# Linear attention: a triangular inverse built by doubling 32-wide and 64-wide blocks, in place of a factored solve by block powers

## The chip, the cores and the metric

The kernel runs on one core of a Trainium2 chip. The metric is the device time of one execution in microseconds. The engines are TensorE (PE in the profile), VectorE (DVE), ScalarE (ACT), GpSimd (POOL) and the DMA queues. Each engine takes its instructions in the order in which they were written and waits at a semaphore until the work it needs is done; an engine that waits also holds up everything queued behind the waiting instruction.

## The reference, cut to what matters

Two layers run after each other: attention and experts, then linear attention ("gated delta rule") and routed experts. The change lies in the linear attention alone, which takes 8 batches of 256 tokens with 6 heads. Its recurrence is, per token:

```
def _step(S, xs):
    qt, kt, vt, gt, bt = xs
    S = S * jnp.exp(gt)[..., None, None]
    pred = jnp.einsum('bhk,bhkv->bhv', kt, S)
    delta = (vt - pred) * bt[..., None]
    S = S + jnp.einsum('bhk,bhv->bhkv', kt, delta)
    return (S, jnp.einsum('bhk,bhkv->bhv', qt, S))
```

The kernel does it for 128 tokens at a time. Within such a half the deltas of all tokens solve a triangular system: with A the strictly lower 128x128 matrix of decayed key products, (I + A) delta = right side. The right side holds the values and, for the second half, the keys. There are 12 such matrices for a batch ("units": 6 heads by 2 halves).

## The kernel before, in words

The function `batches` is a software pipeline over t = 0 to 9. In pass t it works on four batches at once, each in another stage: c = t+1 (projection, convolution, norms), m = t (scores, decays, the matrix A and its small diagonal inverses), s = t-1 (the solve, state and output), d = t-2 (gate, output projection). `run(b, f, ...)` issues f if batch b exists. Each engine has its own list of such calls, written out by hand, and that list is its order. So seven passes (t = 1 to 7) have the batches m and s, and the passes 1 to 6 have c as well.

What matters in a pass, by engine:

- PE: `scores` (L2134, three pairs of heads into two PSUM banks, so the second and third pair wait for DVE's `products`), `job` (L1339, projection for c), `turn_keys`, `turn_values`, `turn_low` (transposes), the solve of s, `new_state` (L2244), `known` (L2261), `outputs` (L2277), `project_out` (L2299), `all_norms` (L2116, the sums of squares for c), `gates` (L2175).
- DVE: `products` (L1717), `convolve` (L1358, 18 steps for c), `fold_odd` (L1734) and `shuffles` (L1743), `scan` (L1701, 6), `column_product` and `column_sum` (L1753, L1761: the 16x16 diagonal inverses, 15 dependent columns), `off_diagonal` (L1725), `second_values` (L1791), `mean_square` (L1803), `add_out` (L1808), `keys` (L1621).
- ACT: copies out of PSUM, `fold_even` (L1974, must be done before `fold_odd`), `norm_roots` (L1918, L1924, after `all_norms`), `scan_starts` (L1984), `squares` (L2022, before `mean_square`), `gate_silu` (L1912).

The solve of s before: D is the block diagonal of the sixteen-wide inverses (`tdT`), L the part of A off it (`low`). `n_product` makes N = D L, its transpose, and N squared: 36 products of 128x128 (L2208). Then `solve_blocks` applies D, and `step` 0 to 3 apply (I - N) and three times N squared, each as 24 products of 128x64 weights with 64 or 96 columns (L2216), with a DVE addition (L1775) for each half-set of steps 1 to 3. POOL and DVE write `tdT` (L1627).

## Time and profile before

| | us |
|---|---|
| median of 3 runs | 1380.96 (1378.22 to 1382.22) |
| the profiled execution | 1384.09, its span 1382.5 |
| PE busy | 1207.8 (87% of the span) |
| DVE busy | 881.8 (64%) |
| ACT busy | 612.7 (44%) |
| POOL busy | 94.7 (7%) |

The busy shares are over all layers. The linear attention's passes lie between 880 and 1282 us. One pass in the steady state takes 45.5 us. A row of the timeline gives the start of a group of like instructions, its length, engine, line, operation, output and inputs, shape, count, and in brackets the idle time of the engine just before it with what ended it. The last of a row of PE's overlaps the next row's start by some 0.07 us, so the time that a group takes from PE is the distance of the starts. A float32 product stands in the trace as two records ("x48" is 24 products).

### The profile page before, as it was taken

Reading aid. Unit: us, or ns where it says so; the run is one execution under the profiler, and the core shown is the slowest. Engines: PE = TensorE matmul, PEld = TensorE weight load, DVE = VectorE, ACT = ScalarE, POOL = GpSimd, SP = SyncE. Lnnn points to the kernel's source line nnn. Section 1 sums busy time; section 2 is a strip of 40 time slices with the busy share of each in tenths; the row PEclk is TensorE's granted clock in tenths of the full one; section 3 lists DMA queues with packets and bytes.
Section 4 is the critical chain, followed back from the end, with each engine's and each line's share of the span. In section 5 each row is a group of like instructions: output and inputs, shape, how many; then the busy total and the mean of one; then the engine's idle time right before and its main releaser. Section 6 shows DMA issues by size and latency. Waiting matters only on the chain. (4 is left out here: it accounts for less than half of the span.)

```text
span 1382.5 us, 24134 instructions
## 1 busy us (share of the span) xinstructions
PE 1207.8 (87%) x8826; PEld 1027.0 (74%) x8826; DVE 881.8 (64%) x2593; ACT 612.7 (44%) x1559; POOL 94.7 (7%) x103
## 2 busy tenths in 40 slices
PE   4999999899999974999899997279999999898478
PEld 3888789788878873888788897257777777677255
DVE  3767376375737656666567565688778887775423
ACT  3635454353444433434343432455675557444211
POOL 1000000000000001000000001110222022211000
PEclk9999999999999976999999996669999999999689
DMA  8010000000000020000000001100000000000322
GB/s 277 1 62 1 1 1 1 0 0 0 0 1 1 1 85 0 1 1 0 3 1 0 1 1 48 53 9 20 27 27 2 27 28 27 2 2 2 99 71 98
DMA packets 25722, 33.96 MB, mean 25 GB/s; under 512 B 4781, under 2 KB 21005, under 8 KB 25613
## 3 DMA queue, kind: packets, MB, share of 16 engines
q1 hardware_dynamic: 25612, 32.52, 7.2%
q8 instruction: 67, 1.10, 0.3%
q14 instruction: 43, 0.34, 0.1%
HBM read 30.34 MB, written 2.17 MB: 24 GB/s over the span
## 5 line engine op out<-in xcount | busy, mean ns | idle before, releaser
L986 PE MATMUL b_ps<-ln_high,b_high 128*128 128x512 f32 x256 | 102.2, 399 | 26.1 <-PEq L61 20.9
L333 DVE TENSOR_REDUCE a_negmax<-a_ps 128x1 f32<-128x128 f32 x128 | 37.2, 291 | 115.5 <-PE a_ps L514 106.9
L986 PE MATMUL b_ps<-ln_high,b_low 128*128 128x512 f32 x256 | 101.9, 398 | 0.0
L986 PE MATMUL b_ps<-ln_low,b_high 128*128 128x512 f32 x256 | 101.8, 398 | 0.0
L889 DVE TENSOR_TENSOR gate_up_raw<-gate_up_raw,b_ps 128x512 f32<-128x512 f32 x64 | 43.2, 686 | 91.7 <-PE b_ps L986 59.6
L553 PE MATMUL a_ps<-a_wo_high,a_oT 128*128 128x256 f32 x512 | 94.9, 284 | 2.0 <-DVE a_oT L359 2.0
L1013 PE MATMUL b_ps<-b_wd_high,b_mid 128*128 128x256 f32 x512 | 96.4, 283 | 0.0
L945 ACT ACTIVATE gate_up_raw<-b_ps 128x512 f32<-128x512 f32 x64 | 37.5, 598 | 121.0 <-PE b_ps L986 120.9
L477 PE MATMUL a_ps<-ln_high,a_w_high 128*128 128x512 f32 x160 | 69.1, 432 | 15.5 <-PEq L61 15.5
L553 PEld LDWEIGHTS a_ps<-a_wo_high,a_oT 128*128 128x128 f32 x512 | 79.7, 189 | 2.9 <-DVE a_oT L359 2.9
L1013 PEld LDWEIGHTS b_ps<-b_wd_high,b_mid 128*128 128x128 f32 x512 | 80.7, 189 | 0.6
L986 PEld LDWEIGHTS b_ps<-ln_high,b_high 128*128 128x128 f32 x256 | 49.3, 193 | 37.1 <-issue 27.3
L514 PE MATMUL a_ps<-a_kT,a_qT 128*128 128x256 f32 x256 | 76.5, 381 | 0.0
L428 ACT ACTIVATE a_probs<-a_ps,a_negmax 128x128 f32<-128x128 f32 x128 | 46.9, 366 | 64.2 <-DVE a_negmax L335 64.2
L1358 DVE SCALAR_TENSOR_TENSOR c_chan<-c_ps,c_taps,c_chan 128x255 f32<-128x255 f32 x144 | 68.0, 475 | 9.5 <-ACT c_chan L1347 8.0
L1013 PE MATMUL b_ps<-b_wd_low,b_mid 128*128 128x256 f32 x256 | 72.1, 282 | 0.0
L553 PE MATMUL a_ps<-a_wo_low,a_oT 128*128 128x256 f32 x256 | 71.9, 281 | 0.0
L414 ACT COPY a_qT<-a_ps 128x512 f32<-128x512 f32 x64 | 37.5, 586 | 70.8 <-PE a_ps L477 70.7
L344 DVE COPY a_pT<-a_ps 128x384 f32<-128x384 f32 x128 | 64.7, 547 | 0.0
L477 PE MATMUL a_ps<-ln_high,a_w_low 128*128 128x512 f32 x160 | 63.7, 398 | 0.0
L477 PE MATMUL a_ps<-ln_low,a_w_high 128*128 128x512 f32 x160 | 63.2, 395 | 0.0
L441 ACT CAST a_oT<-a_ps 128x512 fp32r<-128x512 f32 x64 | 37.5, 585 | 55.9 <-PE a_ps L537 55.9
(356 smaller groups left out, 3118.1 us busy)
## 6 DMA issues: line engine op xcount, KB each, us to landing
d_slots<-in_D_packed SPq DMA_DIRECT2D x16, 433.0 KB, 4.7
c_a_all<-a_scratch SPq DMA_DIRECT2D x8, 768.0 KB, 3.7
x<-in_hidden SPq DMA_DIRECT2D x4, 512.0 KB, 10.6
a_raw<-in_A_q SPq DMA_DIRECT2D x4, 512.0 KB, 8.6
gate_up_raw<-in_A_o SPq DMA_DIRECT2D x1, 2048.0 KB, 13.9
gate_up_raw<-in_B_g SPq DMA_DIRECT2D x1, 2048.0 KB, 12.1
gate_up_raw<-in_B_u SPq DMA_DIRECT2D x1, 2048.0 KB, 8.4
b_wd<-in_B_d SPq DMA_DIRECT2D x1, 2048.0 KB, 9.3
```

Of the source, the lines that this page charges most:

```text
L344: nc.vector.tensor_copy(pT[:, h % 2, b, :], ps[:, PTB[b], 0:QW]).then_inc(pT_copied, 1)
L414: nc.scalar.copy(dst, ps[:, PROJ[job % 2], :]).then_inc(proj_taken, 1)
L428: nc.scalar.activation(probs[:, h % 2, b, 0:P], ps[:, SC[b], 0:P], ACT.Exp, bias=negmax[:, h % 2, 2 * b:2 * b + 1], accum_out=rowsum[:, h ...
L441: nc.scalar.copy(oT[:, 0, h % HALF, :], ps[:, OTB[h % 2], :]).then_inc(oT_copied, 1)
L477: mm = nc.tensor.matmul(ps[:, PROJ[job % 2], :], wpart, xpart, start=(j == 0), stop=(j == len(passes) - 1))
L514: nc.tensor.matmul(ps[:, SC[b], P:QW], q[:, chunk(b, 1)], k[:, 2 * b * P:(2 * b + 2) * P], start=False, stop=True, skip_group_check=True). ...
L553: mm = nc.tensor.matmul(ps[:, PROJ[t % 2], 0:HID], opart, wpart, start=(k == 0 and j == 0), stop=(k == HALF - 1 and j == len(passes) - 1))
L889: nc.vector.tensor_tensor(product[:, m, :], silu[:, m, :], ps[:, UP[m], :], ALU.mult).then_inc(product_ready, 1)
L945: nc.scalar.activation(silu[:, m, :], ps[:, GATE[m], :], ACT.Silu).then_inc(silu_ready, 1)
L986: mm = nc.tensor.matmul(ps[:, bank, :], wpart, xpart, start=(j == 0), stop=(j == len(passes) - 1))
L1013: mm = nc.tensor.matmul(ps[:, DOWN[q % 3], at:at + HID], midpart, wpart, start=(j == 0), stop=(j == len(passes) - 1))
L1358: self.nc.vector.scalar_tensor_tensor(self.chan[0:m, j, k:], self.place(j)[:, 0:SEQ - k], self.taps[0:m, j, TAPS - 1 - k:TAPS - k], self.c ...
```

## The change: what it does

The inverse of I + A is now built whole, by doubling: two diagonal inverses X and Y with the block B between them give the inverse of the block of twice the size, whose corner is -Y B X. `seeds` (DVE) spreads the sixteen-wide inverses into 32-wide fields and transposes them. `pair_part` and `pair_inverses` make the 32-wide inverses of all four quarters (and their transposes), `quarter_part` and `quarter_inverses` the 64-wide ones, `half_part` and `corner` the last corner. The products up to 64-wide blocks are 32x32 weights with 32 columns at four places of the array, 48 + 48 + 36 + 24 + 36 = 192 of them; the last 24 have 64x64 weights and 64 columns. `solve` applies the whole inverse once, as 24 products. In between, ACT copies parts out of PSUM (`copy_part16`, `copy_part32`, `copy_part64`, `place_corner`) and puts blocks in their place (`place_second`, `place_first`, `place_off`), and DVE subtracts (`join_pairs`). POOL's part (`inverses`) and DVE's `step` are gone. The calls of the other stages are written in another order on PE, ACT and DVE, and the PSUM banks are dealt out anew.

The core of the diff (the new products in full, the lists as their changed parts):

```diff
-                def step(b, k, s):
-
-                    dve.wait_ge(S["step_ready"], at("step_ready", b, 2 * k + s + 1))
-                    w = WIDTHS[s]
-                    dve.wait_ge(S["z_copied"], at("z_copied", b, s + 1))
-                    nc.vector.tensor_tensor(y[:, s, 0:w], z[:, s, 0:w], ps[:, SET_BANKS[s], 0:w], ALU.add
-                                            ).then_inc(S["step_done"], 1)
+                def join_pairs(b):
+
+                    dve.wait_ge(S["a_done"], at("a_done", b, 1))
+                    if b >= 1:
+                        dve.wait_ge(S["half_copied"], at("half_copied", b - 1, 2))
+                    nc.vector.tensor_tensor(flat(inv32T[:]), flat(inv16T[:]), ps[:, INV32_BANKS[0], 0:WIDE32],
+                                            ALU.subtract).then_inc(S["pair_ready"], 1)
+                    dve.wait_ge(S["a_done"], at("a_done", b, 2))
+                    nc.vector.tensor_tensor(flat(inv32[0:96]), flat(inv16[0:96]), ps[0:96, INV32_BANKS[1], 0:WIDE32],
+                                            ALU.subtract).then_inc(S["pair_ready"], 1)
...
+                def place_off(b):
+
+                    act.wait_ge(S["b_done"], at("b_done", b, 1))
...
+                    nc.scalar.mul(secondT[QUARTERS[2], :, 2 * SUB:], between(QUARTERS[2]), -1.0
+                                  ).then_inc(S["half_copied"], 1)
+                    nc.scalar.mul(firstT[QUARTERS[0], :, 2 * SUB:], between(QUARTERS[0]), -1.0)
+                    nc.scalar.mul(first[QUARTERS[1], :, 0:2 * SUB], between(QUARTERS[1]), -1.0
+                                  ).then_inc(S["half_copied"], 1)
...
+                def pair_part(b):
+
+                    pe.wait_ge(S["seed_ready"], at("seed_ready", b, 1))
...
+                    for u in range(UNITS):
+                        for q, rows in enumerate(QUARTERS):
+                            mm = nc.tensor.matmul(ps[rows, PART16_BANK, cols32(u)], low[rows, b % 2, u, rows],
+                                                  inv16T[rows, u, :], start=True, stop=True)
+                    mm.then_inc(S["pa_ready"], 1)
+
+                def pair_inverses(b):
+
+                    pe.wait_ge(S["seed_ready"], at("seed_ready", b, 2))
+                    pe.wait_ge(S["pa_copied"], at("pa_copied", b, 1))
...
+                def quarter_part(b):
+
+                    pe.wait_ge(S["pair_ready"], at("pair_ready", b, 1))
...
+                def quarter_inverses(b):
+
+                    pe.wait_ge(S["pair_ready"], at("pair_ready", b, 2))
+                    pe.wait_ge(S["pb_copied"], at("pb_copied", b, 1))
...
+                def solve(b, s):
...
+                    pe.wait_ge(S["inverse_done"], at("inverse_done", b, 2))
+                    src = right[:, b % 2, s]
+                    for h, half, cols in rights(s):
+                        for rows, inverse in zip(HALF_ROWS, (firstT, secondT)):
+                            mm = nc.tensor.matmul(ps[rows, SET_BANKS[s], cols], inverse[:, h * HALVES + half, :],
+                                                  src[:, cols], start=True, stop=True)
+                    mm.then_inc(S["y_ready"], 1)
...
                     c, m, s, d = t + 1, t, t - 1, t - 2
+                    run(m, scores, 0)
                     run(c, job, 0)
                     run(c, job, 1)
-                    run(m, scores, 0)
-                    run(s, n_product, 0)
-                    run(s, n_product, 1)
-                    run(s, n_product, 2)
+                    run(s, pair_part)
                     run(m, scores, 2)
-                    run(s, n_product, 3)
+                    run(m, turn_values, 0)
+                    run(m, turn_values, 1)
+                    run(s, pair_inverses)
...
+                    run(s, quarter_part)
                     run(d, turn_out, 0)
                     run(d, turn_out, 1)
...
                     run(m, scores, 4)
-                    for q in range(PAIRS + 2, 3 * PAIRS):
-                        run(s, n_product, q)
-                    run(s, solve_blocks, 0)
-                    run(s, solve_blocks, 1)
+                    run(s, quarter_inverses)
+                    run(s, half_part)
                     run(c, job, 2)
                     run(c, job, 3)
+                    run(s, corner)
                     run(m, turn_keys)
```

Three places in the instruction lists (the change has its own line numbers, some 30 to 70 higher; names: `c_square` holds the squares that `all_norms` sums, `c_kq` the normalised queries and keys that `scores` needs, `cb_osq` the squares of the output, `cb_ms` their mean). First PE, the end of pass 2 before, from the first `outputs` on (L2261 is `known`, L2299 the second half of `project_out`, whose first half stands further up):

```order
L2277 MATMUL c_ps<-cb_y,cb_aq 64x64 x11
L2116 MATMUL c_ps<-c_square,c_head_ones 128x256 [waits c_l_ready,c_square_ready] x3
L2261 MATMUL c_ps<-c_state,cb_wkT 128x256 [waits c_wkT_copied,c_state_copied]
L2263 MATMUL c_ps<-c_state,cb_wkT 128x128
L2299 MATMUL c_ps<-c_wo,first_xnT 128x256 [waits c_oT_copied]
L2299 MATMUL c_ps<-c_wo,first_xnT 128x256 x2
L2271 MATMUL c_ps<-c_state,cb_kqg 128x256
L2271 MATMUL c_ps<-c_state,cb_kqg 128x128
L2277 MATMUL c_ps<-cb_x,cb_aq 64x64 [waits c_x1_ready]
L2277 MATMUL c_ps<-cb_x,cb_aq 64x64 x11
L2175 MATMUL c_ps<-c_wgate,all_xnT 128x384 [waits c_l_ready]
L2175 MATMUL c_ps<-c_wgate,all_xnT 128x384
```

And with the change, from the second `outputs` (L2342) to the first product of the new solve:

```order
L2342 MATMUL c_ps<-cb_x,cb_aq 64x64 x11
L2146 MATMUL c_ps<-c_square,c_head_ones 128x256 [waits c_l_ready,c_square_ready] x3
L2207 MATMUL c_ps<-c_wgate,all_xnT 128x384 [waits c_l_ready]
L2207 MATMUL c_ps<-c_wgate,all_xnT 128x384
L2207 MATMUL c_ps<-c_wgate,all_xnT 128x384 [waits c_l_ready]
L2207 MATMUL c_ps<-c_wgate,all_xnT 128x384
L2164 MATMUL c_ps<-c_kq 128x256 [waits c_kq_vector,c_kq_pool]
L2164 MATMUL c_ps<-c_kq 128x256 x3
L1341 MATMUL c_ps<-all_xnT,c_win 128x256 [waits c_out_added,c_conv_step]
L1341 MATMUL c_ps<-all_xnT,c_win 128x256 x3
L2228 MATMUL c_ps<-cb_inv16T,cb_low 32x32 [waits c_conv_step,c_l_ready,c_seed_ready]
```

The norms (L2116, now L2146) stood ahead of `known` and now stand behind both `project_out` calls and the second `outputs`; the first `project_out`, which waits for the twelfth convolution step, stood ahead of them too; and the scores of the next pass stand ahead of the projections of the next pass, not behind. Second DVE, the end of a pass before, from the first `mean_square` (L1803) to the second:

```order
L1803 TENSOR_REDUCE cb_ms<-cb_osq 128x6 [waits c_o_done,c_osq_ready]
L1761 TENSOR_REDUCE c_inv<-cb_prod 128x12 [waits c_inv_step]
L1358 SCALAR_TENSOR_TENSOR c_chan<-c_ps,c_taps,c_chan 128x254 [waits c_conv_step]
L1753 TENSOR_TENSOR cb_prod<-c_inv,c_urep 128x12x15 [waits c_inv_step]
L1808 TENSOR_TENSOR x<-x,c_ps 128x512 [waits c_out_ready]
L1761 TENSOR_REDUCE c_inv<-cb_prod 128x12 [waits c_inv_step]
L1621 TENSOR_TENSOR c_kq<-c_chan,cb_rnorm 128x256 [waits c_kT_ready,c_rnorm_ready]
L1621 TENSOR_TENSOR c_kq<-c_chan,cb_rnorm 64x256 [waits c_kT_ready,c_rnorm_ready]
L1753 TENSOR_TENSOR cb_prod<-c_inv,c_urep 128x192 [waits c_inv_step]
L1358 SCALAR_TENSOR_TENSOR c_chan<-c_ps,c_taps,c_chan 128x253 [waits c_conv_step]
L1761 TENSOR_REDUCE c_inv<-cb_prod 128x12 [waits c_inv_step]
L1803 TENSOR_REDUCE cb_ms<-cb_osq 128x6 [waits c_o_done,c_osq_ready]
```

And with the change, from the last row ahead of the second `mean_square` (L1810) on:

```order
L1760 TENSOR_REDUCE c_inv<-cb_prod 128x12 [waits c_inv_step]
L1810 TENSOR_REDUCE cb_ms<-cb_osq 128x6 [waits c_o_done,c_osq_ready]
L1754 TENSOR_TENSOR cb_prod<-c_inv,c_urep 128x12x13 [waits c_inv_step]
L1360 SCALAR_TENSOR_TENSOR c_chan<-c_ps,c_taps,c_chan 128x255 [waits c_tap_ready]
L1760 TENSOR_REDUCE c_inv<-cb_prod 128x12 [waits c_inv_step]
L1815 TENSOR_TENSOR x<-x,c_ps 128x512 [waits c_out_ready]
L1754 TENSOR_TENSOR cb_prod<-c_inv,c_urep 128x12x14 [waits c_inv_step]
L1360 SCALAR_TENSOR_TENSOR c_chan<-c_ps,c_taps,c_chan 128x254 [waits c_conv_step]
L1760 TENSOR_REDUCE c_inv<-cb_prod 128x12 [waits c_inv_step]
L1628 TENSOR_TENSOR c_kq<-c_chan,cb_rnorm 128x256 [waits c_kT_ready,c_rnorm_ready]
L1628 TENSOR_TENSOR c_kq<-c_chan,cb_rnorm 64x256 [waits c_kT_ready,c_rnorm_ready]
```

The second `mean_square` stood behind `keys` (L1621) and now stands ahead of it, with two columns, `add_out` and two convolution steps between. Third ACT, between the copies of the solve and `fold_even` (`cb_diag`), before:

```order
L1964 ACTIVATE cb_nN<-c_ps 128x512 [waits c_n_ready]
L2039 COPY first_xnT<-c_ps 128x384 [waits c_oT_ready] x2
L1964 ACTIVATE cb_nN<-c_ps 128x512 [waits c_n_ready] x2
L1974 ACTIVATE cb_diag<-cb_aq,c_even_neg 32x192 [waits c_folded,c_aq_ready]
L1974 ACTIVATE cb_diag<-cb_aq,c_even_neg 32x192 x3
L1365 ACTIVATE c_chan<-c_chan 128x256 [waits c_conv_step] x2
```

And with the change:

```order
L2071 COPY first_xnT<-c_ps 128x384 [waits c_oT_ready] x2
L1984 ACTIVATE cb_secondT<-c_ps 32x12x32 [waits c_b_done]
L1986 ACTIVATE cb_firstT<-c_ps 32x12x32
L1987 ACTIVATE cb_first<-c_ps 32x12x32
L2011 ACTIVATE cb_diag<-cb_aq,c_even_neg 32x192 [waits c_folded,c_aq_ready]
L2011 ACTIVATE cb_diag<-cb_aq,c_even_neg 32x192 x3
L1367 ACTIVATE c_chan<-c_chan 128x256 [waits c_conv_step] x2
```

`fold_even` stood behind the sixth of nine copies and now stands behind `place_off`, which waits for the last 32-wide product.

## Rows read from the trace of the kernel before

**Rows 1.** One pass: length, busy PE, PEld, DVE, ACT, POOL, granted clock, DMA share, GB/s.

```profile
1065.23:1110.76 45.53, 42.46 (x477) 34.82 (x476) 36.97 (x115) 27.83 (x71) 8.80 (x9) 1.00 0.06 21
```

**Rows 2.** Timeline of PE, the start of the solve in passes 1, 7 and 8.

```profile
928.11 5.49 PE L2208 MATMUL c_ps<-cb_tdT,cb_low 128*128 128x128 f32 x24 [0.26 <-DVE cb_tdT L1627]
...
1203.75 4.36 PE L2208 MATMUL c_ps<-cb_tdT,cb_low 128*128 128x128 f32 x24 [2.21 <-ACT cb_gate L1912]
...
1242.73 2.92 PE L2208 MATMUL c_ps<-cb_tdT,cb_low 128*128 128x128 f32 x24 [1.58 <-ACT cb_gate L1912]
```

**Rows 3.** Timeline of PE within one pass: narrow and wide products.

```profile
1084.92 0.87 PE L2157 MATMUL c_ps<-ident,c_chan 128*128 128x128 f32 x6
1085.72 1.91 PE L2216 MATMUL c_ps<-cb_z,cb_n2T 128*64 128x64 f32 x48
...
1100.38 0.92 PE L2277 MATMUL c_ps<-cb_y,cb_aq 128*64 128x64 f32 x24
1101.23 1.56 PE L2116 MATMUL c_ps<-c_square,c_head_ones 128*128 128x256 f32 x6
...
1103.57 1.56 PE L2299 MATMUL c_ps<-c_wo,first_xnT 128*128 128x256 f32 x6
...
1106.57 2.85 PE L2175 MATMUL c_ps<-c_wgate,all_xnT 128*128 128x384 f32 x8
1109.25 1.89 PE L1339 MATMUL c_ps<-all_xnT,c_win 128*128 128x256 f32 x8
```

**Rows 4.** Timeline of ACT: copies, `fold_even` and the chain behind the norms.

```profile
1072.75 0.86 ACT L2039 COPY first_xnT<-c_ps 128x384 f32<-128x384 f32 x2
...
1076.45 1.83 ACT L1974 ACTIVATE cb_diag<-cb_aq,c_even_neg 32x192 f32<-32x192 f32 x4
...
1103.52 0.66 ACT L1918 ACTIVATE cb_rnorm<-c_ps 128x256 f32<-128x256 f32 x2
...
1105.34 1.27 ACT L1984 ACTIVATE cb_start_at<-ident,c_beta 128x128 f32<-128x128 f32 x4
1106.68 0.49 ACT L2022 ACTIVATE cb_osq<-c_ps 128x384 f32<-128x384 f32 x1
```

**Rows 5.** Timeline of DVE within the same pass.

```profile
1078.31 1.69 DVE L1734 SCALAR_TENSOR_TENSOR cb_diag<-cb_aq,c_odd_neg,cb_diag 32x192 f32<-32x192 f32 x4 [2.09 <-ACT cb_diag L1974]
...
1097.73 0.48 DVE L1358 SCALAR_TENSOR_TENSOR c_chan<-c_ps,c_taps,c_chan 128x253 f32<-128x253 f32 x1
1098.12 0.65 DVE L1775 TENSOR_TENSOR cb_y<-cb_z,c_ps 128x480 f32<-128x480 f32 x1
...
1099.57 0.42 DVE L1780 TENSOR_TENSOR c_state<-c_ps,c_own 128x256 f32<-128x256 f32 x1
...
1103.68 0.49 DVE L1791 TENSOR_TENSOR cb_x<-cb_y,c_ps 128x320 f32<-128x320 f32 x1 [1.86 <-PE c_ps L2263]
...
1105.19 0.54 DVE L1803 TENSOR_REDUCE cb_ms<-cb_osq 128x6 f32<-128x384 f32 x1
...
1107.66 0.86 DVE L1621 TENSOR_TENSOR c_kq<-c_chan,cb_rnorm 128x256 f32<-128x256 f32 x2
...
1109.62 0.54 DVE L1803 TENSOR_REDUCE cb_ms<-cb_osq 128x6 f32<-128x384 f32 x1
```

**Rows 6.** Short stretches: length, PE busy (records), granted clock, DMA share, GB/s.

```profile
851.00:855.07 4.07, 4.07 (x20) 0.50 0.00 0
...
972.00:974.00 2.00, 1.12 (x9) 1.00 0.00 0
...
976.00:978.00 2.00, 2.00 (x11) 0.50 0.00 0
```

**Rows 7.** Timeline of PE in pass 0, at half clock, and scores of pass 4 at full.

```profile
897.95 2.08 PE L2134 MATMUL c_ps<-c_kq 32*128 32x256 f32 x8 [2.68 <-DVE cb_aq L1717]
899.96 3.48 PE L1339 MATMUL c_ps<-all_xnT,c_win 128*128 128x256 f32 x8
...
1070.00 1.13 PE L2134 MATMUL c_ps<-c_kq 32*128 32x256 f32 x8
```

More of the change, by code:

```diff
@@ L2065, in _ @@
                         n.copy(act, ps, 2)
-                    run(s, copy_n, PAIRS + 1)
-                    run(s, copy_n, PAIRS + 2)
+                    run(s, place_off)
                     run(m, fold_even)
@@ L2212, in multiply @@
-                def multiply(s, mat, src, signal, kept=False, onto=False):
-                    for i, (h, half, cols) in enumerate(rights(s)):
-                        for rows in HALF_ROWS:
-                            mm = nc.tensor.matmul(ps[rows, SET_BANKS[s], cols], mat[:, h * HALVES + half, rows],
-                                                  src[:, cols], start=not onto and (i == 0 or not kept), stop=not kept,
-                                                  skip_group_check=kept or onto)
-                    mm.then_inc(S[signal], 1)
@@ new lines, in half_part @@
+                def half_part(b):
+                    upper, lower = HALF_ROWS
+                    if b == 0:
+                        pe.wait_ge(S["cleared"], at("cleared", 0, 1))
+                    pe.wait_ge(S["half_copied"], at("half_copied", b, 1))
+                    for i, us in enumerate(UNIT_SETS):
+                        for u in range(us.start, us.stop):
+                            mm = nc.tensor.matmul(ps[upper, PART64_BANKS[i], cols64(u)], low[lower, b % 2, u, upper],
+                                                  secondT[lower, u, :], start=True, stop=True)
+                        mm.then_inc(S["pc_ready"], 1)
@@ new lines, in corner @@
+                def corner(b):
+                    upper = HALF_ROWS[0]
+                    pe.wait_ge(S["half_copied"], at("half_copied", b, 2))
+                    for i, us in enumerate(UNIT_SETS):
+                        pe.wait_ge(S["pc_copied"], at("pc_copied", b, i + 1))
+                        for u in range(us.start, us.stop):
+                            mm = nc.tensor.matmul(ps[upper, INV128_BANKS[i], cols64(u)], first[upper, u, :],
+                                                  part64[upper, u, :], start=True, stop=True)
+                        mm.then_inc(S["c_done"], 1)
@@ L2266, in outputs @@
                 def outputs(b, half):
-                    if not half and b + 1 < BATCH:
-                        pe.wait_ge(S["v_ready"], at("v_ready", b + 1, 1))
                     if half:
```

297 lines of the change are left out of this document (148 added, 149 removed).

## The prediction

> **What bounds the kernel now.** I first read the busy time of one pass, then the timelines of PE, DVE and ACT over the same pass. The pass takes 45.53 us, in which PE is busy 42.46, DVE 36.97 and ACT 27.83 at a clock share of 1.00 [rows 1]. So PE is nearly full: 3.07 us of idle time, in short waits. DVE idles 8.6 us. Both are in one ring: each pass starts with work that the last one's end has released, and it is the ring that a new order can lengthen even if every engine has less to do. The solve starts at 928.11 (pass 1), 1203.75 (pass 7) and 1242.73 (pass 8) [rows 2], so the six passes with all four batches take 275.64 us, 45.94 each, and pass 7 takes 38.98. The sum below is made against the profiled execution, 1384.09 us, which is 3.1 above the median of 1380.96.
>
> **What goes and what comes, in busy time.** On PE 36 products of 128x128 go: 24 records took 2.92 us [rows 2], 2.85 without the overlap, so 72 take 8.6. And four of the five rounds of 24 narrower products go, 1.84 each [rows 3], 7.4 in all; the fifth stays as `solve`. New are 192 products of 32x32. The trace has none. The nearest rows are the 64-wide groups: 12 products of 64 columns (24 records) took 0.85 us, from 1100.38 to 1101.23, 71 ns each; 24 products, half of them with 96 columns, took 1.84, which leaves 83 ns for one of 96 [rows 3]. Half as many columns again cost only 12 ns, so by the same slope 32 columns cost 59 ns. I take 59. Bounds: 35 ns (half of 71, if all of it scaled with the columns) and 118 (59 at half clock). That is 11.3 us for 192, and some 2.4 for the 24 last ones, at twice 50 since they all lie at one place of the array. PE: 42.5 - 16.0 + 13.7 = 40.2 us. DVE loses six additions of 0.57 and one spread, and gains two subtractions, a spread and a transpose of 384 columns at about 0.5 to 1.0 each; it ends near 35. ACT swaps eleven copies for fourteen smaller ones. POOL loses its two spreads, for which the second group of products waited; nothing in the ring waits for POOL otherwise but the second half of `keys`' work, which it has done before DVE. So busy time alone says a little faster.
>
> The Trainium skill ("TensorEngine Tiling", the section on performance considerations, instruction overhead) speaks against such small products: about 60 cycles of overhead for each, so that few columns save nothing. By it a record would cost 25 ns at full clock, a product 50, an estimate from that page. The rows show 35 ns a record at 64 columns, so the trace says more, not less; the forecast would be 1.7 us a pass lower by the page's figure.
>
> **The ring after the change, step by step.** I follow one full pass from the start of `pair_part` to the next. Times are distances of starts from the rows.
>
> A. PE, 15.0 us. `pair_part` 48 products 2.8; `scores` 1.06 (a row of 1.13 less the overlap) [rows 7]; `turn_values` 0.80 [rows 3]; `pair_inverses` 84 products 5.0; `quarter_part` 24, 1.4; `turn_out` 0.7 (six transposes, as `turn_values`); `scores` 1.06; `quarter_inverses` 36, 2.1. PE doesn't wait here: ACT's copy of 0.38 [rows 4] lies under scores, DVE's two subtractions under `quarter_part` and `turn_out`. But DVE waits at each subtraction, since it has only 1.2 us of `products` and three convolution steps to do between.
>
> B. ACT, 3.2 us. `place_off` needs the last of those products: three copies, 0.4 to 0.5 each, then `fold_even` 1.83 [rows 4]. Before, `fold_even` waited for no product of the solve as late as this. DVE stands at `fold_odd` and has had nothing to do since its last `products`, four us.
>
> C. DVE, 18.3 us, from `fold_odd` to the twelfth convolution step. Before, the same work ran from 1078.31 to the end of a row at 1097.73, 19.9 us, with 0.5 of waits and five additions (0.57 each, 2.85) that go; `keep_state` (0.5) and `second_values` (0.6) come in, and some 0.6 since columns stand beside each other with no other work between [rows 5]. PE meanwhile runs dry three times: before `corner` (ACT is in `fold_even` and the silus), before `turn_solved_keys` (ACT stands at the silu that needs the ninth convolution step) and before `project_out`.
>
> D. PE, 4.4 us. `project_out` shares its bank with the projections of c, so it needs the twelfth convolution step: two halves of 1.40; then the second `outputs`, 1.6 (1103.57 to 1106.57 is one half and this) [rows 3].
>
> E. Norms, 4.7 us. `all_norms` now comes behind this. Two of its products 1.0, a handoff; ACT's logarithms and exponentials 1.82 (1103.52 to 1105.34), `scan_starts` 1.34, and the `squares` of the second output 0.49 [rows 4]. Before, the norms ran ahead of `known`, and this chain lay beside other work.
>
> F. DVE, 4.1 us. The second `mean_square` needs those squares and now stands ahead of `keys`. From `mean_square` to `keys` was 2.47 with one column and one step; now one product and one step (0.75) more, then `keys` 0.86 [rows 5]. DVE reaches `mean_square` about six us before its input.
>
> G. PE, 3.0 us. The scores of the next pass need `keys`: 1.06 and the two projections 1.82 [rows 3, 7]. PE has been idle for some 4.4 us, since `gates` (2.68) ended. The seeds of the solve are no later: after `keys` two columns and a step, 1.9 (1.1 for one column and step) [rows 5], and the first spread about 1.0.
>
> Sum: 15.0 + 3.2 + 18.3 + 4.4 + 4.7 + 4.1 + 3.0 = 52.7 us, against 45.94. To it comes the clock. After the gap of 2.21 us in pass 7 the 24 records took 4.36 instead of 2.92 [rows 2], and after the idle stretch at 972 us the granted clock was 0.50 at 976 [rows 6]. At that level scores take 2.08 instead of 1.13 and projections 3.48 instead of 1.89 [rows 7]. The 4.4 us gap stands right ahead of G, where that adds up to 2.5; I take 2.0. 54.7 us a pass, 8.8 more, six times: +53 us. Pass 7 has no c, so no norms and no step to wait for: A 15.0, B 3.2, then DVE 18 us, the second half's output and 5 us of columns and seeds come to 39, as before. Pass 8 has a similar chain of PE and ACT in place of the four rounds: about 30 us either way. Pass 0 has no solve; POOL's three clearings lie at its start, under ACT's first norms, and would cost some 2 us if they didn't. 1384.1 + 53 = 1437, less 3 for the median: **1434**.
>
> **The rivals.**
> (1) The ring stays slack and busy time decides, faster: PE 40.2 and the waits of 3.1 as before give 43.3, 2.6 less in seven passes and some in the eighth: 1362. For it: PE is the fullest engine and its work falls. Against: the second `mean_square` and `keys` hang on norms that are issued behind four us more of PE's work than before. It decides from where the ring falls below 45.9, that is if the legs together were 6.8 us shorter. 7%.
> (2) The products overlap fourfold, since they lie at four different places, at 35 ns or less: A shrinks by 4.6, and without the clock's loss the ring is 48.1: +13, 1394. At 25 ns it would be 46.2, no change. 15% between 1385 and 1410.
> (3) The array stays at half clock in the small products. For it: at 851 us PE was busy all of 4.07 us, with products of 12 columns, at 0.50 [rows 6]. Against: 64-wide products run at 1.00 within the pass [rows 1, 3]. Then A grows by up to 11.3 and its scores and transposes by 2: 66 to 68 us, 1384 + 6 x 21 = 1510 at the worst, 1480 if it holds for half of A. 18%.
> (4) The change doesn't do what it says: the dependent hops (PE, ACT, PE, DVE, PE, ACT, PE, ACT, PE, ACT, PE) take as long as the steps they replace, and the loss is theirs alone, not the ring's; then pass 7 and 8 grow as well, by 2 to 4 us each, about 1400. 8%.
>
> **How the numbers follow.** My forecast holds 52%, between 1410 and 1465: 59 ns within 50 and 75 gives -1.7 to +3 a pass, the clock 0 to +2.5 instead of 2.0, so 51 to 58 us a pass. The range goes down to 1390 to take in (2) and (4), and up to 1485 for most of (3). About 0.3% (4 us) is what the runs can tell from no change. Faster 8%: (1) and a little of (2); same 4%: the end of (2); slower 88%.
>
> **What would show it.** In the profile after: a full pass of 51 to 58 us; DVE idle about 6 us before the second `mean_square`, released by ACT's square; PE idle over 3 us before the first scores, released by `keys`, and about 3 before `project_out`, by a convolution step; DVE idle about 4 us before `fold_odd`, released by `fold_even`; 48 small products in about 2.8 us; pass 7 within 1 us of before; no time changed ahead of 920 us. Wrong would be: a pass near 43 us with PE full, or small products of over 100 ns at a clock of 0.50.

## The result, and the profile after

The changed kernel takes 1458.2 us (median of 4 runs, 1455.4 to 1460.38), the kernel before 1381.47 in the same job: the ratio is 1.0559, with a 95% interval of 1.0534 to 1.0584. It is slower by 77 us, 1434 was forecast, and the range reached to 1485. Of all executions told here one, of e2, fell into a slower state of the chip, with a lower granted clock; e2's median is given without it.

The profiled execution took 1460.38 us. One full pass of it, the counterpart of [rows 1], and stretches within that pass: length, busy PE, PEld, DVE, ACT, POOL, granted clock, DMA share, GB/s.

```profile
1084.05:1142.05 58.00, 42.44 (x648) 33.03 (x645) 37.92 (x111) 29.27 (x75) 6.32 (x6) 0.79 0.05 17
1088.20:1095.24 7.04, 0.00 (x0) 0.03 (x1) 6.46 (x11) 6.36 (x18) 3.29 (x3) 0.74 0.00 0
1095.24:1100.96 5.72, 5.72 (x16) 3.77 (x16) 4.61 (x9) 0.42 (x1) 1.63 (x2) 0.50 0.42 146
1110.40:1114.15 3.75, 2.48 (x27) 2.34 (x25) 0.50 (x1) 3.63 (x9) 0.00 (x0) 0.73 0.02 4
1114.15:1119.40 5.25, 3.78 (x9) 2.54 (x9) 4.72 (x35) 2.52 (x7) 0.00 (x0) 0.50 0.00 0
1119.40:1123.50 4.10, 4.09 (x28) 3.33 (x28) 0.02 (x1) 1.10 (x3) 0.00 (x0) 0.50 0.00 0
1126.30:1142.05 15.75, 10.88 (x99) 8.54 (x95) 13.57 (x41) 5.42 (x14) 0.00 (x0) 1.00 0.01 2
```

PE is as busy as before, 42.44 us (products at half clock count nearly twice: `scores` 2.08 us instead of 1.13), but the pass is 12.5 us longer, and the granted clock is 0.79 where it was 1.00. One stretch without any product (7.04 us) is followed by one at 0.50, with PE full. From 1110.4 on the clock falls again, to 0.50 until 1123.5, behind idle times of only 1.27 and 1.48 us. The last 15.75 us run at 1.00.

Timeline of PE through the same pass: start, duration, source line, count, and the idle time ahead of it with what ended that. The lines are L2164 `scores`, L1341 projections, L2228 `pair_part`, L2280 `half_part`, L2291 `corner`, L2366 `project_out`.

```profile
1084.05 1.56 PE L2146 MATMUL c_ps<-c_square,c_head_ones 128*128 128x256 f32 x6
1085.44 2.74 PE L2207 MATMUL c_ps<-c_wgate,all_xnT 128*128 128x384 f32 x8
1095.24 2.08 PE L2164 MATMUL c_ps<-c_kq 32*128 32x256 f32 x8 [7.06 <-DVE c_kq L1628]
1097.25 3.78 PE L1341 MATMUL c_ps<-all_xnT,c_win 128*128 128x256 f32 x8
1100.96 1.34 PE L2228 MATMUL c_ps<-cb_inv16T,cb_low 32*32 32x32 f32 x96
...
1104.11 0.99 PE L2240 MATMUL c_ps<-cb_part,cb_inv 32*32 32x32 f32 x94
...
1111.70 2.52 PE L2280 MATMUL c_ps<-cb_secondT,cb_low 64*64 64x64 f32 x24 [1.27 <-ACT cb_secondT L1984]
1114.15 3.78 PE L1341 MATMUL c_ps<-all_xnT,c_win 128*128 128x256 f32 x8
1119.41 2.79 PE L2291 MATMUL c_ps<-cb_part,cb_first 64*64 64x64 f32 x24 [1.48 <-ACT cb_part L1993]
...
1137.79 2.83 PE L2366 MATMUL c_ps<-c_wo,first_xnT 128*128 128x256 f32 x12 [3.27 <-DVE c_chan L1360]
```

DVE in the same pass, with the ends of its waits (compare [rows 5]; L1810 is `mean_square`, L1628 `keys`, L1735 `fold_odd`, L1710 `keys_by_token`).

```profile
1088.71 0.55 DVE L1810 TENSOR_REDUCE cb_ms<-cb_osq 128x6 f32<-128x384 f32 x1 [7.97 <-ACT cb_osq L2054]
1089.18 2.04 DVE L1754 TENSOR_TENSOR cb_prod<-c_inv,c_urep 128x156 f32<-128x156 f32 x1
...
1092.35 1.34 DVE L1754 TENSOR_TENSOR cb_prod<-c_inv,c_urep 128x168 f32<-128x168 f32 x1
...
1094.24 0.86 DVE L1628 TENSOR_TENSOR c_kq<-c_chan,cb_rnorm 128x256 f32<-128x256 f32 x2
...
1114.54 1.69 DVE L1735 SCALAR_TENSOR_TENSOR cb_diag<-cb_aq,c_odd_neg,cb_diag 32x192 f32<-32x192 f32 x4 [3.64 <-ACT cb_diag L2011]
...
1124.12 0.36 DVE L1710 TENSOR_TENSOR cb_ktok<-c_ps,cb_E 128x192 f32<-128x192 f32 x1 [4.70 <-ACT cb_right L1950]
```

The waits over the whole execution: engine, tile, line, whom it waited for; us in total, times, longest.

```profile
PE c_ps L2164 <- DVE c_kq L1628: 48.8, 8, 7.1
DVE cb_ms L1810 <- ACT cb_osq L2054: 44.2, 7, 9.3
DVE cb_diag L1735 <- ACT cb_diag L2011: 27.2, 8, 3.9
DVE cb_ktok L1710 <- ACT cb_right L1950: 21.6, 7, 5.0
PE c_ps L2366 <- DVE c_chan L1360: 16.2, 5, 3.3
```

`pair_part` starts at 931.55 in pass 1, at 1272.42 in pass 7 and at 1315.71 in pass 8. Against [rows 2] the six full passes take 340.87 us instead of 275.64 (+65.2, 56.8 us each), the start lies 3.4 later, pass 7 takes 43.29 instead of 38.98 (+4.3), and what follows until the end of the span 3.3 more. That is the whole difference of the two profiled executions, 76.3. The six passes are not alike: 49.90, 63.00, 56.51, 58.00, 56.07 and 57.39 us. The pass shown is the only one of passes 2 to 6 in which `project_out` took 2.83 us; in passes 2 and 6 it took 5.46, at half clock, and 4.37 and 4.12 in passes 3 and 5.

### The profile page after: what moved, and what is told of

Same layout as the page of the kernel before. It is cut to its first block and busy times, and to the rows that moved or that the text cites. A ratio compares the mean times of both kernels' runs of the same rounds, so it can differ in the third digit from the quotient of the medians.

```text
span 1458.8 us, 26683 instructions
## 1 busy us (share of the span) xinstructions
PE 1208.2 (83%) x10170; PEld 1012.2 (69%) x10170; DVE 884.2 (61%) x2570; ACT 623.8 (43%) x1591; POOL 77.5 (5%) x90
## 5 line engine op out<-in xcount | busy, mean ns | idle before, releaser
L2164 PE MATMUL c_ps<-c_kq 32*128 32x256 f32 x192 | 37.6, 522 | 52.1 <-DVE c_kq L1628 48.8
L986 PEld LDWEIGHTS b_ps<-ln_high,b_high 128*128 128x128 f32 x256 | 49.2, 192 | 37.4 <-issue 27.6
L1341 PE MATMUL c_ps<-all_xnT,c_win 128*128 128x256 f32 x192 | 73.1, 549 | 0.3 <-DVE c_chan L1360 0.3
L2164 PEld LDWEIGHTS c_ps<-c_kq 32*128 32x128 f32 x192 | 22.6, 246 | 61.4 <-issue 49.0
```

The costliest lines, as they stand in the source:

```text
L986: mm = nc.tensor.matmul(ps[:, bank, :], wpart, xpart, start=(j == 0), stop=(j == len(passes) - 1))
L1341: mm = nc.tensor.matmul(self.place(j), self.win[:, c, col:col + m], self.xnT[:, c, b * SEQ:(b + 1) * SEQ], start=(c == 0), stop=(c == DC - 1))
L2164: mm = nc.tensor.matmul(ps[:, SCORE_BANKS[h % 2], k * 2 * P:(k + 1) * 2 * P], kq[rows, h // 4, 0, half_cols(k)], kq[rows, h // 4, :, half_ ...
```

## The experiments

The theories. **Order**: the change put two things ahead of others in queues that run in order (norms behind the second output, the second `mean_square` ahead of `keys`), and these make the ring. **Tree**: the steps that double the blocks hop between PE, ACT and DVE, and each hop stands in front of work that the other engines wait for. **Clock**: idle time of PE is paid twice, since the next products run at half clock. **Price**: the small products themselves. None of the edits changes what is computed. Times are medians; each ratio is to the kernel before on the same chip.

**e1_norms_early, e2_mean_late, e3_both.** The changed kernel with one or both of the two moves undone.

```diff
 PE  (e1, e3)          run(c, job, 5)
+                      run(c, all_norms)
                       run(s, known)
...
                       run(s, outputs, 1)
-                      run(c, all_norms)
 DVE (e2, e3)          run(m, column_sum, 11)
-                      run(s, mean_square, 1)
...
                       run(m, columns, 15, 16)
+                      run(s, mean_square, 1)
                       run(m, seeds)
```

> The kernel after with one call moved: all_norms of the next batch stands ahead of known, not behind the second outputs. Theory 'order' (the ring runs through the late norms and the second mean_square ahead of keys): the logarithms and exponentials then lie beside project_out, and the square of the second output follows its product at once; the leg from the norms to mean_square falls from 4.7 us to about 0.5 behind the output, 4 us a pass, six passes: 1458 - 25 = 1433, a little more if the shorter idle time keeps the clock. Theory 'hops' (the chain of dependent blocks of the doubling sets the pass): no change, 1455 to 1460. Theory 'clock' alone (the half clock is what costs): less than 10 us, since PE still idles before the scores.

> The kernel after with the second mean_square moved behind the last column, ahead of seeds, as it stood before. Theory 'order': keys then waits only for the exponentials, 3 us behind the norms, not for the square and what stands between; scores start some 5 to 7 us earlier in each of six passes: 1458 - 36 = about 1422. The output's root, and with it gate and silu on ACT, come later, which may give back some of it. Theory 'hops': no change.

> Both moves together. Theory 'order': DVE does not stop between second_values and seeds; the next pass starts when DVE has made its seeds, about 11 us earlier; and PE keeps its clock in scores and projections, 2.5 to 3 us more, and perhaps in what follows: a pass of 42 to 47 us, total 1365 to 1395. Theory 'hops': still above 1440. Theory 'clock': the granted clock in the stretch from the scores to the solve says it; if it stays at 0.50 there, the total stays above 1400.

Measured: e1 1440.82 (ratio 1.0438, 1.0393 to 1.0483), e2 1441.02 (1.0372, 1.0294 to 1.0450), e3 1428.64 (1.0344, 1.0302 to 1.0385). The norms are worth about 17 us, where 25 were expected. The later `mean_square` is worth 17 by the medians and 26 by the ratios (e2's executions lie between 1426.5 and 1441.67), where 36 were expected. Both together give 30 of the 77. My expectation for e3 missed by 34 us at its nearer end. The wait moved: in e3 DVE doesn't wait at `mean_square` any more, but these waits stay, and the six full passes still take 51.7 us on average.

```profile
DVE cb_diag L1735 <- ACT cb_diag L2011: 26.4, 8, 3.6
DVE cb_ktok L1710 <- ACT cb_right L1950: 23.1, 7, 5.0
```

**e4_before_reordered.** The kernel before, with its norms behind the second output, `second_values` and both `mean_square` ahead of column 12, and nothing of the new inverse.

```diff
 PE   run(s, outputs, 0)
-     run(c, all_norms)
      run(s, known)
      run(d, project_out, 1)
      run(s, outputs, 1)
+     run(c, all_norms)
 DVE  run(c, convolve, 14, 15)
+     run(s, second_values)
+     run(s, mean_square, 0)
+     run(s, mean_square, 1)
      run(m, column_product, 12)
-     run(s, second_values)
...
-     run(s, mean_square, 0)             # stood behind column_product 13
...
-     run(s, mean_square, 1)             # stood behind the last column
```

> The kernel before, its solve untouched, with the order of the kernel after at this one place: all_norms behind the second outputs on PE, both mean_square calls ahead of the twelfth column and keys on DVE. Theory 'order': it loses most of what the change lost: DVE waits at mean_square for 6 to 8 us, then 4 to 6 us to keys, and the scores come 5 to 10 us later in each of six passes: 1381 + 30 to 60, about 1420. Theory 'hops' or 'clock': within 10 us of 1381.

1411.72 us, ratio 1.0214 (1.0177 to 1.0252): the order alone costs the old inverse 28 to 30 us, as much as undoing it gives back to the new one. Its six full passes take 50.8 us each, 4.9 more than in the kernel before. The same two waits appear, in a kernel that has no small product:

```profile
DVE cb_ms L1803 <- ACT cb_osq L2022: 41.3, 8, 6.5
PE c_ps L2134 <- DVE c_kq L1621: 13.0, 4, 4.3
```

**e5_filled.** The changed kernel, PE kept busy while it waits for the keys.

```diff
+ def fill(c):
+     pe.wait_ge(S["ln_ready"], at("ln_ready", c, 3))
+     for k in range(16):
+         nc.tensor.matmul(ps[:, NORM_BANKS[0], 0:VALS], r.ident[:], wgate[:, 0, :], start=True, stop=True)
...
  run(m, gates, 1)
+ run(c, fill)
```

> The changed kernel with 16 products of 128x384 more on TensorE behind the gate products of every pass, into a bank that nobody reads; they fill the 7.06 us in which TensorE waited for the keys (1088.20 to 1095.24, where the granted clock fell to 0.74 and then to 0.50). The answer is unchanged. Theory 'clock' (an idle TensorE is given half the clock, and the ring pays for it right behind the wait): scores and the two projections go from 5.7 us to about 3 and the first small products from 1.34 to about 0.85, so 3 to 4 us a full pass are won: about 1435. If the clock does not hang on this wait, or the time is not on the ring: 1458, or a little more, since the 16 products (5.5 us at full clock) must fit the gap. If they stay at half clock they take 11 us and the kernel becomes slower by up to 4 us a pass, about 1480.

1471.33 us, ratio 1.0655 (1.0627 to 1.0683). I had sized the fill wrongly: a product of 384 columns is two records of 0.33 us, so 16 took 10.4 us, at full clock, and not 5.5. They end 3.4 us behind the moment at which the keys are ready. Yet the kernel lost only 1.7 us a pass (58.5 against 56.8). The timeline of PE shows what came back:

```profile
1097.63 10.48 PE L2214 MATMUL c_ps<-c_wgate,ident 128*128 128x384 f32 x32
1108.05 1.13 PE L2164 MATMUL c_ps<-c_kq 32*128 32x256 f32 x8
1109.11 1.99 PE L1341 MATMUL c_ps<-all_xnT,c_win 128*128 128x256 f32 x8
1111.03 1.02 PE L2234 MATMUL c_ps<-cb_inv16T,cb_low 32*32 32x32 f32 x96
```

Scores, projections and the first small products take 4.1 us instead of 7.2 in the profile after. So in this pass the idle stretch cost its length and 3 us more behind it. The fill came 3.4 us too late and gave 3 us back; what makes up the rest of the 1.7 us wasn't traced. A fill of the right size was not tried.

**e6_double_narrow.** The changed kernel, every product of `pair_part` issued twice (`for u in 2 * tuple(range(UNITS))`).

> The changed kernel with the 48 products of 32x32x32 of the first step of every pass issued twice, the same values to the same place: 96 records more in each of 8 passes, on the leg from the first small product to the inverse. It is the price of a small product alone. The prediction's 59 ns a product: 2.8 us a pass, 1458 + 22 = 1480. The 17 to 28 ns of the trace of after (96 records in 0.81 us at full and 1.37 us at a fallen clock): 0.8 to 1.4 us a pass, 1465 to 1469. If the leg has slack: 1458.

1478.93 us, ratio 1.0713 (1.0670 to 1.0756), 20.7 more for 384 products, 54 ns each. All of it lies in the six full passes (60.24 us each instead of 56.8); pass 7 and what follows it became no longer, so for the 288 products of the full passes it is 71 ns each. The total is what the prediction's price gave, 1480, but not for its reason. The doubled group is 2.13 us long instead of 1.34:

```profile
1110.37 2.13 PE L2228 MATMUL c_ps<-cb_inv16T,cb_low 32*32 32x32 f32 x192
```

That is 0.8 us in this pass and some 5 in the six full ones. Another 8 are idle time inside and between the groups of small products, for which the profile names no releaser ("issue"). The longest of them over passes 1 to 7, in the changed kernel

```profile
PE c_ps L2246 <- issue: 5.0, 4, 1.9
```

and in e6,

```profile
PE c_ps L2246 <- issue: 5.9, 3, 2.1
PE c_ps L2255 <- issue: 5.7, 3, 2.1
PE c_ps L2228 <- issue: 3.7, 2, 2.1
```

Whether the doubling made them is open: over the six full passes such idle time is 7.8 us in the changed kernel and 15.5 in e6, but also 14.4 in e2, 11.4 in e3 and 15.3 in e8, which have no product more than the changed kernel. The kernel before has none of it. The remaining 7 us weren't tied to one place. `project_out` isn't it: its half-clock lengths, 5.46 us in two passes, stand in the changed kernel too.

**e7_keys_first, e8_fold_early.** On e3. e7 turns the keys ahead of the inverses of 64. e8 also takes the last scores ahead of `quarter_part`, the last two `products` ahead of the convolution steps 3 to 5, and `fold_even` ahead of `place_first` and `place_off`. In both, `half_part` now waits for `keys_by_token` as well, and `turn_keys` for `join_pairs` instead of a copy of ACT's.

```diff
 PE   run(m, scores, 4)                 # e7
+     run(m, turn_keys)                 # stood behind corner
      run(s, quarter_inverses)
 PE  +run(m, scores, 4)                 # e8; stood ahead of quarter_inverses
      run(s, quarter_part)
+     run(m, turn_keys)
 ACT  run(s, copy_part32)
+     run(m, second_keys)               # e8; in e7 just ahead of place_off
+     run(m, fold_even)                 # e8; stood behind place_off
      run(s, place_first)
 DVE  run(m, products, 5)               # e8: both ahead of convolve 3 to 5
+     run(m, keys_by_token)             # stood behind column_product 1
      run(m, fold_odd)
```

> The kernel of e3 (norms and second mean_square back in the old order) and, beside it, the keys turned before the inverses of 64 instead of behind the corner: TensorE turn_keys ahead of quarter_inverses, ScalarE second_keys ahead of place_off, VectorE keys_by_token ahead of fold_odd. In e3 VectorE waited 3.30 us a pass at keys_by_token for ScalarE, in the middle of its columns. Theory 'order of the first half' (the tree is put ahead of work that the other engines wait for): 3 us a pass less, 1428.6 - 18 = 1410. Theory 'busy time and clock' (the pass is full anyway): same as e3, 1428.

> e7 and, beside it, the last scores ahead of the products of quarter_part, the last two score products of VectorE ahead of the convolution steps 3 to 5, and ScalarE fold_even and second_keys right behind copy_part32, ahead of place_first, the output copies and place_off. In e3 VectorE waited 3.04 us for the last scores and 3.48 us for fold_even; fold_odd could then begin some 4 to 5 us earlier. Theory 'order of the first half': 4 us a pass less than e7, about 1385. Theory 'busy time and clock', or the doubling steps now late by the 1.9 us of fold_even ahead of place_first and place_off: within 5 us of e7.

e7 1424.87 (1.0328, 1.0270 to 1.0385), e8 1441.39 (1.0442, 1.0396 to 1.0489). Both are misses: e7 is not told apart from e3, and e8 is 13 us slower than it. Of the two waits that e3 had left, the one at `keys_by_token` falls from 23.1 us to 3.6 in both. The one at `fold_odd` stays in e7 (27.6) and falls to 10.1 in e8. DVE waits for the new state instead; the first line is of e7, the second of e8, and in each one wait of some 16 us is that of the last batch, which the changed kernel has too (15.4):

```profile
DVE c_state L1787 <- PE c_ps L2316: 28.5, 6, 16.6
```

```profile
DVE c_state L1787 <- PE c_ps L2316: 60.9, 8, 15.6
```

PE's wait for `place_off` ahead of `half_part` (L2283) grew with it, from 4.8 us in e7 to, in e8,

```profile
PE c_ps L2283 <- ACT cb_secondT L1984: 21.8, 7, 4.1
```

So in e8 DVE is not what ends last in the first half of the pass. The chain from the pairs over the doubling to the solve and the state is, and its copies come later by `fold_even`, which takes 1.85 us.

**e9_state_late, e10_tree_fill.** e9 is e8 with DVE's columns up to 7 and `off_diagonal` 0 and 1 ahead of `keep_state`, and the convolution steps 9 to 11 ahead of `second_values`. e10 is e9 with the hops of the tree served first and its waits filled:

```diff
 PE   run(s, quarter_inverses)
+     run(c, job, 2)
+     run(c, job, 3)
      run(s, half_part)
-     run(c, job, 2)
-     run(c, job, 3)
 ACT  run(s, place_first)
+     run(s, place_off)
      run(d, copy_oT, 0)
      run(d, copy_oT, 1)
-     run(s, place_off)
      silu 0, silu 1
+     run(s, copy_part64)
      tap 2, tap 3
-     run(s, copy_part64)
      run(s, place_corner)
```

> e8 and, beside it, another order on VectorE alone: keep_state behind column 7 (it stood behind column 3, where VectorE waited 5.45 us in a pass of e8 for the new state), off_diagonal 0 and 1 behind column 6, 2 behind column 8, and the convolution steps 9 to 11 ahead of second_values (project_out waited 3.10 us for step 11 in e8). Theory 'the wait only changes its place in queues that run in order' (the inverse's chain on TensorE and ScalarE, from the pairs to the solve, is what ends last, and VectorE's columns behind the state are a second part of the same ring): with the columns taken out of that ring 4 to 6 us a full pass are won against e8, 1441 - 30 = 1410. Theory 'busy time and half clock of TensorE are the bound' (41.08 us busy of 51.20): at most 1 us a pass, 1435.

> e9 and, beside it, the tree's own hops filled: TensorE's projections 2 and 3 ahead of half_part (in e8 TensorE stood still for 4.12 us there, its clock fell to 0.50, and half_part and the projections then ran at half clock, 2.82 and 3.78 us), and on ScalarE place_off ahead of the output copies and copy_part64 ahead of taps 2 and 3 (the corner waited 1.48 us for it). Theory 'the tree's hops are the ring': 1.5 us for the corner and up to 3 us for full clock in half_part and the projections, so 3 to 4 us a full pass less than e9: about 1390 if e9 comes at 1410. Theory 'VectorE is the bound by then': the same as e9 within 5 us.

e9 1423.06 (1.0316, 1.0273 to 1.0359), 18 less than e8, where 30 were expected; e10 1388.48 (1.0050, 1.0025 to 1.0076), 35 less than e9, where 20 were expected. This edit says most: the same products, copies and columns in another order, and 5.6 us of each full pass go, 4.4 of PE's idle time and 1.2 of its busy time. PE's wait ahead of `half_part` falls from 21.1 to 7.8 us in all. The edit does two things at once, serving the hops on ACT and filling PE's wait, and they weren't run apart. One pass of e10:

```profile
1115.50:1159.60 44.10, 38.39 (x645) 30.58 (x644) 37.29 (x111) 29.00 (x76) 6.18 (x7) 0.88 0.07 22
```

Its six full passes take 271.3 us, 4.4 less in all than in the kernel before (0.7 a pass). PE is busy 38.39 us instead of 42.46 in the pass shown, and 2.9 us less on average over the six. The start (+3.2) and the end (+2.2) give the 4.4 back. These are of e10's profiled execution, 1384.97 us, 3.5 below its median.

**e11_jobs_first, e12_clear_of_pool.** On e10. e11 puts the projections 0 and 1 ahead of the first scores and the second `mean_square` behind `keys`. e12 leaves PE alone:

```diff
 DVE (e12)
-     run(d, add_out)
      run(m, column_product, 13)
+     run(d, add_out)
      run(c, convolve, 16, 17)
      run(m, column_sum, 13)
+     run(c, convolve, 17, 18)
      run(c, keys)
+     run(s, mean_square, 1)             # stood behind column 15
      run(m, column_product, 14)
-     run(c, convolve, 17, 18)
      run(m, column_sum, 14)
```

> e10 and, beside it, the projections 0 and 1 ahead of the first scores on TensorE, as in the kernel before, and the second mean_square of VectorE directly behind the keys, ahead of the last columns. In a pass of e10 TensorE waited 1.90 us for the keys and then did the two projections at half clock in 3.63 us, VectorE waited 2.19 us for the taps made from them, and ScalarE waited 3.83 us for the second mean_square, with the root, a table load, the gate silus and the last convolution silus behind it. Theory 'what is left is order': the projections fill TensorE's wait at full clock (1.99 us), the taps come 2 us earlier, so about 2 us in each of 8 passes: 1388 - 16 = 1372, faster than the kernel before (1383). Theory 'the new inverse has more work than the old one, and its pass can not be shorter than the old': the same as e10, 1388, since VectorE's 37.3 us busy and its chain behind the scores stay what they are.

> e10 (TensorE's order as there) with another order of VectorE's last columns alone: the column product 13 (128x168) ahead of add_out and of the convolution step 16, so that these two, which read the array's banks, fall into the 1.8 us in which GpSimd multiplies the outputs by the gate, and step 17, the keys and the second mean_square directly behind. In e10 that product took 1.60 us on average and 2.02 us where GpSimd's multiplication ran beside it, against 0.45 us in the kernel before. Theory 'two tensor_tensor of VectorE and GpSimd on the chip's own memory hold each other up, and the new order puts them side by side': the product falls to about 0.45 us, VectorE's pass is 1.1 to 1.5 us shorter, and ScalarE's root, table load, silus and the taps of the next pass come 2 us earlier, so 1 to 3 us in each of 6 passes: 1388 - 6 to 18 = 1370 to 1382. If the keys or the second mean_square are held up in its place, or the ring is the tree's on TensorE and ScalarE as in e11 (2.85 us idle ahead of the pairs): 1388, and no change.

e11 1394.58 (1.0088, 1.0062 to 1.0115): a miss, not faster than e10 and by the medians 6 us slower, though the intervals of the two ratios just overlap. PE has the projections done earlier, then stands 2.85 us ahead of the pairs, and the scores behind run at half clock:

```profile
1115.76 1.13 PE L2225 MATMUL c_ps<-cb_inv16T,cb_low 32*32 32x32 f32 x96 [2.85 <-DVE cb_inv16T L1766]
1117.55 2.08 PE L2161 MATMUL c_ps<-c_kq 32*128 32x256 f32 x8 [0.66 <-DVE cb_aq L1718]
```

e12 1388.85 (1.0040, 1.0019 to 1.0061): not told apart from e10. Its row shows the contention as expected, and that it only moved: column product 13 (128x168) fell from 1.60 to 0.64 us on average, and `keys` and the last column product were held up instead. DVE and POOL in one pass of e12:

```profile
1147.95 0.45 DVE L1754 TENSOR_TENSOR cb_prod<-c_inv,c_urep 128x168 f32<-128x168 f32 x1
...
1149.31 0.32 DVE L1760 TENSOR_REDUCE c_inv<-cb_prod 128x12 f32<-128x168 f32 x1
1149.55 0.47 DVE L1360 SCALAR_TENSOR_TENSOR c_chan<-c_ps,c_taps,c_chan 128x253 f32<-128x253 f32 x1
1149.94 1.72 DVE L1628 TENSOR_TENSOR c_kq<-c_chan,cb_rnorm 128x256 f32<-128x256 f32 x2
...
1153.03 1.71 DVE L1754 TENSOR_TENSOR cb_prod<-c_inv,c_urep 128x192 f32<-128x192 f32 x1
```

```profile
1149.11 1.82 POOL L1679 TENSOR_TENSOR cb_o<-cb_o,cb_gate 128x768 f32<-128x768 f32 x1 [2.27 <-ACT cb_o L2056]
1152.90 1.47 POOL L1682 TENSOR_TENSOR cb_o<-cb_o,cb_ms 128x768 f32<-128x768 f32 x1 [1.97 <-ACT cb_ms L2063]
```

No version beat the kernel before; e10 and e12 come within 0.5% of it.

## Why the prediction was right, and where its sum was off

The mechanism held: a ring through all engines, not busy time, sets the pass, and the late norms and the early `mean_square` are in it. The total was 3.3 us a pass too low in the pass shown (54.7 against 58.00) and 2.1 on average. Some legs were off by more and cancelled, so that the sum came this near is in part luck. The whole kernel was forecast to lose 53 us and lost 77; half of the 24 between lies in the six full passes and half outside them. The legs of the pass shown run between starts in its rows:

| leg | forecast | measured | |
|---|---|---|---|
| A, `pair_part` to the end of `quarter_inverses` | 15.0 | 9.4 | small products mis-sized |
| B, ACT to `fold_odd` | 3.2 | 4.1 | |
| C, `fold_odd` to `project_out` | 18.3 | 23.3 | a wait left out |
| D, `project_out` and the second output | 4.4 | 4.3 | |
| E, norms to `mean_square` | 4.7 | 4.7 | |
| F, `mean_square` to the scores | 4.1 | 6.5 | columns held up by POOL |
| G, scores and projections, with the clock | 5.0 | 5.7 | |

- **A, the price of 59 ns, failed.** `pair_part`'s 96 records took 1.28 us from its start to that of the scores, and the 94 of `pair_inverses` 0.84 to the next group, 27 and 18 ns a product. The slope taken from 96 to 64 columns didn't go on. That products at four places of the array ran beside each other, as rival (2) had it, fits; the same products at one place were not run. The Trainium skill's figure ("TensorEngine Tiling", performance considerations, instruction overhead) would be 25 ns a record, an estimate from its 60 cycles; the rows show 9 to 13, so it isn't a floor here. Rival (2) lost all the same, since it took the rest of the ring as forecast. In the kernel's whole time e6 puts a product at 54 ns, more than a group's length shows. The prediction also left out that the groups stall: 7.8 us of "issue" idle time in the six passes, 1.3 a pass. The 64-wide products of `half_part` and `corner` had been priced at twice 50 ns, a figure that no row gave; 12 of them took 1.61 us at full clock, 134 ns each:

```profile
1055.01 1.61 PE L2280 MATMUL c_ps<-cb_secondT,cb_low 64*64 64x64 f32 x24 [1.18 <-ACT cb_secondT L1984]
1060.04 1.58 PE L2291 MATMUL c_ps<-cb_part,cb_first 64*64 64x64 f32 x24 [1.50 <-ACT cb_part L1993]
```

- **B** is 0.9 us longer, since ACT still had a copy of `first` and the output copies (1109.76 to 1111.16) ahead of `place_off`.
- **C, the wait that I left out.** The prediction said that PE runs dry before `corner`, and gave DVE 18.3 us without waits. But `turn_keys` stands behind `corner` on PE and `second_keys` behind `place_corner` on ACT, and DVE's `keys_by_token` needs both: 4.70 us. Of the 5.0 us by which C was short, 4.7 are this wait. `half_part` (0.58) and the projections (0.50) ran ahead of it at a low clock, and `corner` (0.50) in it. e7 and e8 show that removing the wait alone brings nothing, and e10 that the tree behind it is in the ring.
- **D and E** came as written in the pass shown. In passes 2 and 6 D was 2.6 us longer, with `project_out` at half clock, which the prediction didn't foresee. e1 to e4 confirm the mechanism of the order from both sides, at about 30 us.
- **F** is 2.4 longer: two column products took 2.04 and 1.34 us beside POOL. I had priced them from rows in which nothing held them up. In the kernel before, the groups of 128x156 and 128x168 products took (us in total, mean ns)

```profile
L1753 DVE TENSOR_TENSOR cb_prod<-c_inv,c_urep 128x168 f32<-128x168 f32 x8 | 3.6, 446 | 0.0
L1753 DVE TENSOR_TENSOR cb_prod<-c_inv,c_urep 128x156 f32<-128x156 f32 x8 | 3.4, 424 | 0.0
```

and in the changed one

```profile
L1754 DVE TENSOR_TENSOR cb_prod<-c_inv,c_urep 128x156 f32<-128x156 f32 x8 | 14.2, 1777 | 0.0
L1754 DVE TENSOR_TENSOR cb_prod<-c_inv,c_urep 128x168 f32<-128x168 f32 x8 | 7.5, 942 | 0.1
```

- **G and the clock** were sized nearly right: 2.0 us were taken, and e5 shows 3. One of the rows behind that term was no like case: from 972 to 974 us PE was idle for 0.88 us [rows 6], not for 4.4. Rival (3), half clock in the small products themselves, fell for most of them: in the full passes they ran at 1.00, except `pair_part` in three of the six (1.34 to 1.37 us instead of 1.02) and the last group in passes 2 and 6 (0.52 and 0.50). In passes 7 and 8 `pair_part` ran at 0.50 and took 1.51 and 1.50 us. What ran at 0.50 were scores, projections, `half_part` and `corner`, each behind idle time of PE. But the idle time right ahead doesn't settle the level: in pass 3 `half_part` and `corner` ran at full clock behind 1.18 and 1.50 us (the two rows above), in the pass shown at half behind 1.27 and 1.48. Whether the small products ahead of them had a part in it wasn't tested, so rival (3) isn't ruled out for these.
- **Passes 7, 8 and 0** were forecast unchanged, and took 11.0 us more (4.3, 3.3 and 3.4). Pass 7 and 8 are rival (4)'s sign: the dependent hops of the tree do cost time where no norms are in the way. So forecast and rival (4) were both true, and e10 says that the order around the hops was worth more, 5.6 us in each full pass. The 3.4 us at pass 0 weren't tested; POOL's three clearings lie there, but in e3, e8 and e11, where they lie as well, the first `pair_part` starts at 924.8, 927.7 and 925.9, no later than before, so the order has a part in it.
- The signs named in the prediction came out: a pass of 56.8 on average (51 to 58; two of the six lie outside, 49.90 and 63.00), DVE idle before the second `mean_square` 7.97 (about 6), PE idle before the scores 7.06 (over 3), before `project_out` 3.27 (about 3), DVE before `fold_odd` 3.64 (about 4), no time changed ahead of 920 us (pass 0's norms start at 915.39 instead of 915.62). Not so the 2.8 us for 48 small products, and pass 7 within 1 us.

## What to carry to other kernels

A new algorithm with fewer and smaller steps is worth what its slowest hop leaves: here the new inverse can do with some 3 us less of PE a pass (e10), and came with 12.5 us more of idle time of PE in the pass shown and half the clock behind it. Before writing such a chain into queues that run in order, list for each hop what stands ahead of it on the receiving engine and what stands behind it that others wait for; serve the hops first and fill the sender's waits with independent work (e10 won 35 us by the two together). And take away waits from the chain that ends last: cutting the longest visible wait moved it to the next place in e3, e7, e8, e11 and e12.

## What the runs showed of the hardware that I had not expected

- Products of 32x32x32 at four places of the array follow each other at 9 to 13 ns a record, two records a product, far below the 35 ns a record of the 64-wide ones in the kernel before [rows 3]. The 64-wide products of `half_part` took 67 ns a record at full clock. But the small groups have idle time inside or behind them, up to 2.1 us, with no releaser (9.3 us in passes 1 to 7 of the changed kernel, 17 in e6). Whether the instructions arrive late there is not shown.
- Two-input operations of DVE on the chip's own memory are held up by POOL's on the same: 0.42 us (128x156) became 2.04, the column product of 128x192 took 1.71 instead of 0.50, and `keys` 1.72 instead of 0.86, each beside a POOL multiplication of 1.5 to 1.8 us. A reduction (0.32) and a convolution step that reads the array's bank (0.47) were not, in the same stretch of e12.
- An idle PE of 7.04 us was followed by 5.72 us at half clock with PE full. With the same stretch filled (e5) the clock stayed at 1.00.
